# Full gathers of 128 rows, and one set of columns for layer 0's three terms

## The diff under test

The rows of all chunks are gathered in one list: 19 gathers of 128 rows and one of 64, in place of 24 of 104. A chunk's 312 rows now span three or four gathers, each stored as soon as it has landed (27 stores in place of 24). In layer 0, `z_hi` is multiplied with HI and with LO in two rounds of 200 columns, and with `z_lo` x HI all three terms are summed in the first 200 columns; the addition on VectorE is left out for the layer 0 passes.

```diff
--- before.py
+++ after.py
@@ -63,15 +63,34 @@
 assert FIELDS % 2 == 1 and PAIR_ROWS <= P
 
 
-GATHERS = 3
-GATHER_FIELDS = FIELDS // GATHERS
-GATHER = GATHER_FIELDS * CHUNK_BATCH
-assert GATHER_FIELDS * GATHERS == FIELDS and GATHER <= P
+OWN_ROWS = OWN * FIELDS
+CHUNK_ROWS = CHUNK_BATCH * FIELDS
+GATHERS = -(-OWN_ROWS // P)
+
+
+def gather_rows(g):
+    return min(P, OWN_ROWS - P * g)
+
 
 LAST_ROW = max(start + step * (TURNS - 1) + run + FIELDS - 2 for start, step, run in zip(STARTS, STEPS, RUNS))
-STORED_GATHERS = LAST_ROW // GATHER_FIELDS + 1
-COPIES, REST = divmod(STORED_GATHERS, GATHERS)
-X_ROWS = STORED_GATHERS * GATHER_FIELDS
+
+
+def store_parts(c):
+
+    first, end = CHUNK_ROWS * c, CHUNK_ROWS * (c + 1)
+    parts = []
+    for g in range(first // P, (end - 1) // P + 1):
+        start, stop = max(first, P * g), min(end, P * (g + 1))
+        row = (start - first) // CHUNK_BATCH
+        copies = 1 + (LAST_ROW - row) // FIELDS
+        parts.append((g, start - P * g, stop - P * g, start - first, copies))
+    return parts
+
+
+STORES = [store_parts(c) for c in range(CHUNKS)]
+X_ROWS = max(-(-(start + stop - begin) // CHUNK_BATCH) + FIELDS * (copies - 1)
+             for parts in STORES for _, begin, stop, start, copies in parts)
+assert X_ROWS > LAST_ROW
 assert X_ROWS >= max(groups * fields for groups, fields in zip(GROUPS, FIELD_TILES))
 
 LAYERS = 3
@@ -240,9 +259,9 @@
         bias = sb(whole, "bias", [P, LAYERS, 2])
         top1_bias = sb(whole, "top1_bias", [P, TOP1 // P])
         ident = sb(whole, "ident", [P, P])
-        all_ids = sb(whole, "all_ids", [P, CHUNKS + 1, GATHERS], I32)
-        table_rows = sb(whole, "table_rows", [P, CHUNKS, GATHERS], I32)
-        gathered = sb(whole, "gathered", [P, CHUNKS, GATHERS, DIM])
+        all_ids = sb(whole, "all_ids", [P, 2, GATHERS], I32)
+        table_rows = sb(whole, "table_rows", [P, GATHERS], I32)
+        gathered = sb(whole, "gathered", [P, GATHERS, DIM])
 
 
 
@@ -270,8 +289,7 @@
         y_mix = mix[(LAST - 3) % BANK_SLOTS][0:1, 0, 0:OWN]
 
         ids_loaded, table_rows_made = sem("ids_loaded"), sem("table_rows_made")
-        gathered_first = [sem(f"gathered_first{q}") for q in range(GATHERS)]
-        gathered_chunk = [sem(f"gathered_chunk{c}") for c in range(CHUNKS)]
+        rows_gathered = [sem(f"rows_gathered{g}") for g in range(GATHERS)]
         x_stored = [sem(f"x_stored{c}") for c in range(CHUNKS)]
         small_loaded, context_loaded = sem("small_loaded"), sem("context_loaded")
         raw_loaded = [sem(f"raw_loaded{n}") for n in range(len(PIECES))]
@@ -334,24 +352,14 @@
             engine.dma_start(mirror[0:PAIR_ROWS, first:first + count], w0_mirror[:, first:first + count]
                              ).then_inc(mirror_loaded[n], 16)
 
-        def store_rows(engine, c, q):
-
-            start = x_rows[c, q * GATHER_FIELDS, :]
-            copies = COPIES + (q < REST)
-            rows = bass.AP(tensor=start.tensor, offset=start.offset,
-                           ap=[[DIM, GATHER], [FIELDS * CHUNK, copies], [1, DIM]])
-            engine.dma_start(rows, gathered[0:GATHER, c, q:q + 1].to_broadcast([GATHER, copies, DIM])
-                             ).then_inc(x_stored[c], 16)
-
         def store_x(engine, c):
-            engine.wait_ge(gathered_chunk[c], 16 * GATHERS)
-            for q in range(GATHERS):
-                store_rows(engine, c, q)
-
-        def store_first(engine):
-            for q in range(GATHERS):
-                engine.wait_ge(gathered_first[q], 16)
-                store_rows(engine, 0, q)
+            for g, begin, stop, first, copies in STORES[c]:
+                engine.wait_ge(rows_gathered[g], 16)
+                start = x_rows[c, 0, :]
+                rows = bass.AP(tensor=start.tensor, offset=start.offset + DIM * first,
+                               ap=[[DIM, stop - begin], [FIELDS * CHUNK, copies], [1, DIM]])
+                engine.dma_start(rows, gathered[begin:stop, g:g + 1].to_broadcast([stop - begin, copies, DIM])
+                                 ).then_inc(x_stored[c], 16)
 
         def load_run(engine, c, n):
             start = x_rows[c, STARTS[n], :]
@@ -361,7 +369,7 @@
             engine.dma_start(place, rows).then_inc(pairs_loaded[c], 16)
 
         def load_pairs(engine, c, runs):
-            engine.wait_ge(x_stored[c], 16 * GATHERS)
+            engine.wait_ge(x_stored[c], 16 * len(STORES[c]))
             for n in runs:
                 load_run(engine, c, n)
 
@@ -419,9 +427,9 @@
                 load_hidden(g, 1, 2)
                 load_fields(g, 1, 0, FIELD_TILES[1], 2)
 
-            sp.dma_start(all_ids[0:GATHER], ids).then_inc(ids_loaded, 16)
+            sp.dma_start(all_ids[:], ids).then_inc(ids_loaded, 16)
             load_mirror(sp, W0_PIECES - 1)
-            store_first(sp)
+            store_x(sp, 0)
             store_x(sp, 1)
             load_pairs(sp, 0, (1,))
             for c in range(1, CHUNKS):
@@ -467,20 +475,14 @@
         def _(pool):
             pool.wait_ge(ids_loaded, 16)
 
-            pool.tensor_tensor(table_rows[0:GATHER], all_ids[0:GATHER, 0:CHUNKS, :],
-                               all_ids[0:GATHER, CHUNKS:CHUNKS + 1, :].to_broadcast([GATHER, CHUNKS, GATHERS]),
-                               ALU.add).then_inc(table_rows_made, 1)
+            pool.tensor_tensor(table_rows[:], all_ids[:, 0], all_ids[:, 1], ALU.add).then_inc(table_rows_made, 1)
             pool.wait_ge(table_rows_made, 1)
-
-            def gather(c):
-                for q in range(GATHERS):
-                    pool.indirect_dma_start(
-                        out=gathered[0:GATHER, c, q, :], out_offset=None, in_=table,
-                        in_offset=bass.IndirectOffsetOnAxis(ap=table_rows[0:GATHER, c, q:q + 1].bitcast(U32), axis=0),
-                    ).then_inc(gathered_chunk[c] if c else gathered_first[q], 16)
-
-            for c in range(CHUNKS):
-                gather(c)
+            for g in range(GATHERS):
+                rows = gather_rows(g)
+                pool.indirect_dma_start(
+                    out=gathered[0:rows, g, :], out_offset=None, in_=table,
+                    in_offset=bass.IndirectOffsetOnAxis(ap=table_rows[0:rows, g:g + 1].bitcast(U32), axis=0),
+                ).then_inc(rows_gathered[g], 16)
 
         @block.scalar
         def _(act):
@@ -668,7 +670,7 @@
             def finish_unit(k):
                 make_lo(k)
                 for p in range(LAST):
-                    if COPIED_AT[p] == k:
+                    if COPIED_AT[p] == k and PASSES[p][0] > 0:
                         add_main(p)
 
             for n in range(W0_PIECES):
@@ -726,6 +728,8 @@
 
 
                 parts = [(hi_made, z_hi, [LO, HI]), (lo_made, z_lo, [HI])]
+                if layer == 0:
+                    parts = [(hi_made, z_hi, [HI]), (hi_made, z_hi, [LO]), (lo_made, z_lo, [HI])]
                 for n, (made, part, halves) in enumerate(parts):
                     pe.wait_ge(made, k + 1)
                     for i in range(count):
@@ -767,7 +771,10 @@
                 if p == 0:
 
                     pe.wait_ge(small_loaded, 16 * 3)
-                pe.wait_ge(totals_made, p + 1)
+                if PASSES[p][0] == 0:
+                    pe.wait_ge(passes_copied, p + 1)
+                else:
+                    pe.wait_ge(totals_made, GRID_PASSES.index(p) + 1)
                 for b in range(BLOCKS):
                     for half in range(2):
                         last = pe.transpose(turned(p)[:, b, P * half:P * (half + 1)],
@@ -881,13 +888,15 @@
     shared["b_top2"] = np.ascontiguousarray(given("b_top2").reshape(TOP2 // P, P).T)
     shared["w_top3"] = np.ascontiguousarray(given("W_top3").reshape(TOP2 // P, P).T)
 
-    by_row = np.repeat(starts, CHUNK_BATCH).reshape(1, GATHERS, GATHER)
+    by_row = np.tile(np.repeat(starts, CHUNK_BATCH), CHUNKS)
     own = []
     for core in range(CORES):
         rows = slice(OWN * core, OWN * (core + 1))
-        by_chunk = given("ids")[rows].reshape(CHUNKS, CHUNK_BATCH, FIELDS).transpose(0, 2, 1).reshape(CHUNKS, GATHERS, GATHER)
+        by_chunk = given("ids")[rows].reshape(CHUNKS, CHUNK_BATCH, FIELDS).transpose(0, 2, 1).reshape(OWN_ROWS)
+        both = np.zeros((2, GATHERS * P), by_chunk.dtype)
+        both[:, :OWN_ROWS] = by_chunk, by_row
         own.append({
-            "ids": np.ascontiguousarray(np.concatenate([by_chunk, by_row]).transpose(2, 0, 1)),
+            "ids": np.ascontiguousarray(both.reshape(2, GATHERS, P).transpose(2, 0, 1)),
             "context_t": np.ascontiguousarray(given("dense_ctx")[rows].T.reshape(4, -1, OWN).transpose(1, 0, 2)),
         })
     return shared, own
```

## What the kernel has to compute

```python
e = jnp.stack([tbl_f[ids[:, f]] for f in range(39)], axis=1)   # x: (512, 39, 32)
hidden = x
for i in range(3):
    z = jnp.einsum('bmd,bnd->bmnd', x, hidden).reshape(B, -1, D)
    cur = relu(jnp.einsum('bcd,co->bod', z, Ws[i]) + bs[i][None, :, None])   # 200 outputs
    if i != 2:
        hidden, direct = cur[:, :100, :], cur[:, 100:, :]
    else:
        direct = hidden = cur
    finals.append(direct)
z = jnp.sum(jnp.concatenate(finals, axis=1), axis=-1)           # (512, 400)
h = jnp.concatenate([z, dense_ctx], axis=1)
h = relu(h @ W_top1 + b_top1)
h = relu(h @ W_top2 + b_top2)
y = h @ W_top3
```

## Where the time went without the edit

| | before |
|---|---|
| device time, median of 3 runs | 384.64 us (384.04 to 387.17) |
| the profiled execution's own time | 384.38 us |
| span in the profile, slowest core | 382.6 us (cores 378.9 to 382.6) |
| PE / DVE / ACT / POOL busy | 91% / 89% / 61% / 8% of the span |
| 36.0 to 69.2 us: PE, DVE busy | 25.74, 26.70 of 33.2 us, DMA share 0.74 |
| 69.2 to 91.5 us: PE, DVE busy | 18.97, 22.27 of 22.3 us, DMA share 0.92 |
| 91.5 to 110 us: PE, DVE busy | 18.49, 18.50 of 18.5 us, DMA share 0.60 |
| PE idle between its first matmul (21.6 us) and 91.5 us | 11.4 us |
| granted TensorE clock, mean of the core | 1.000 |

### One profiled run, no edit

The page is one execution under the profiler, slowest core; times in us unless marked ns, Lnnn a source line. Parts: engine busy times, 40 slices in busy tenths (PEclk is TensorE's granted clock), DMA queues, the critical chain, the costliest instruction groups (busy, mean ns, idle before and its releaser), DMA issues.

```text
span 382.6 us, 6048 instructions; the slowest of 8 cores (378.9 to 382.6 us)
## 1 busy us (share of the span) xinstructions
PE 347.5 (91%) x2359; PEld 342.2 (89%) x2359; DVE 341.6 (89%) x240; ACT 232.0 (61%) x645; POOL 29.5 (8%) x29
## 2 busy tenths in 40 slices
PE   0068977798999999999999999999999999999997
PEld 0068876787999999999999999999999999999997
DVE  1478698999999999999999999999999999999952
ACT  2233465775748594959495846566667676666642
POOL 4788200000000000000000000000000000000000
PEclk9999999999999999999999999999999999999999
DMA  7466669988486938585848282989582847380000
GB/s 215 102 134 139 144 190 252 273 245 254 102 204 170 251 110 219 153 213 149 220 131 232 66 231 73 232 203 222 141 198 82 205 104 183 103 184 2 0 2 0
DMA packets 26557, 60.55 MB, mean 158 GB/s; under 512 B 9170, under 2 KB 15646, under 8 KB 26426
## 3 DMA queue, kind: packets, MB, share of 16 engines
q1 hardware_dynamic: 22810, 55.92, 57.4%
q10 hardware_dynamic: 2952, 3.94, 3.4%
q0 software_dynamic: 768, 0.32, 0.9%
HBM read 57.78 MB, written 2.38 MB: 157 GB/s over the span
## 4 chain that ended last, share of the span: by engine, by line
PE 75%; DMA 7%; POOL 6%; DVE 5%; issue 3%; SPq 2%; POOLq 0%; ACT 0%; ACTq 0%
PE mix L733 71%; POOL gathered L477 6%; DMA fields<-x_rows 4%; DVE z_lo L659 2%; PE mix L773 2%; DMA x_rows<-gathered 2%; DVE z L652 1%; SPq L361 1%; DMA gathered<-table,table_rows 1%; DVE w_split L616 1%; PE mix L786 1%; DMA all_ids<-ids 1%; PE mix L752 1%; SPq L343 1%; PE mix L821 0%
## 5 line engine op out<-in xcount | busy, mean ns | idle before, releaser
L733 PE MATMUL mix<-w_split,z_hi 126*128 126x400 f32 (+2 forms) x1080 | 217.1, 350 | 22.2 <-ACT z_hi L497 22.1
L733 PEld LDWEIGHTS mix<-w_split,z_hi 126*128 126x128 f32 (+2 forms) x1080 | 192.3, 189 | 22.9 <-issue 21.6
L497 ACT ACTIVATE z_hi<-z 126x1792 fp32r<-126x1792 f32 (+4 forms) x95 | 135.8, 1432 | 101.2 <-DVE z L652 76.5
L659 DVE TENSOR_TENSOR z_lo<-z,z_hi 126x1792 fp32r<-126x1792 f32 (+4 forms) x95 | 160.2, 1690 | 0.8 <-ACT z_hi L497 0.8
L652 DVE TENSOR_TENSOR z<-fields,hidden 126x1792 f32<-126x1792 f32 (+3 forms) x81 | 145.2, 1793 | 6.2 <-PE mix L733 4.1
L733 PEld LDWEIGHTS mix<-w_split,z_lo 126*128 126x128 f32 (+2 forms) x1080 | 134.1, 192 | 12.8 <-DVE z_lo L659 12.6
L733 PE MATMUL mix<-w_split,z_lo 126*128 126x200 f32 (+2 forms) x1080 | 135.7, 275 | 9.3 <-DVE z_lo L659 9.3
L548 ACT ACTIVATE mix<-mix,bias 100x32 f32<-100x32 f32 x176 | 45.0, 258 | 0.0
L548 ACT ACTIVATION_READ_ACCUMULATOR mix<-mix,bias 100x1 f32 x176 | 36.5, 207 | 0.0
L477 POOL DMA_INDIRECT gathered<-table,table_rows x24 | 29.1, 1211 | 7.3 <-issue 7.0
L504 ACT ACTIVATE copied<-mix 128x400 f32<-128x400 f32 x23 | 11.6, 503 | 24.5 <-PE mix L733 24.5
(11 more groups left out here) (36 smaller groups left out, 47.8 us busy)
## 6 DMA issues: line engine op xcount, KB each, us to landing
fields<-x_rows SPq DMA_DIRECT2D x16, 882.0 KB
fields<-x_rows SPq DMA_DIRECT2D x16, 756.0 KB
fields<-x_rows SPq DMA_DIRECT2D x16, 640.0 KB, 13.0
hidden<-hidden_rows SPq DMA_DIRECT2D x16, 252.0 KB
pairs<-x_rows SPq DMA_DIRECT2D x7, 351.0 KB
w_raw<-w SPq DMA_DIRECT2D x4, 600.0 KB, 13.1
w_raw<-w SPq DMA_DIRECT2D x3, 700.0 KB, 14.4
hidden<-hidden_rows SPq DMA_DIRECT2D x16, 128.0 KB, 11.0
```

Source lines behind the costliest of these rows:

```text
L497: act.activation(z_hi[slot_of(k)][area(k)], z[slot_of(k)][area(k)], ACT.Copy).then_inc(hi_made, 1)
L659: dve.tensor_tensor(z_lo[slot_of(k)][area(k)], z[slot_of(k)][area(k)], z_hi[slot_of(k)][area(k)].bitcast(F32), ALU.subtract).then_inc(lo_m ...
L733: mm = pe.matmul(place[:, b, 0:len(halves) * MIX], part[slot_of(k)][rows, place_of(k) + i, P * b:P * (b + 1)], w[layer][rows, halves[0]:ha ...
```

## Measured

Slower: a run takes 1.9% more time than it did.

| | before | after |
|---|---|---|
| device time, median | 384.34 us (382.9 to 387.17, 4 runs) | 392.18 us (391.54 to 393.61, 4 runs) |
| ratio to before, 95% interval | | 1.0193 (1.0159 to 1.0227) |
| span of the profiled execution, slowest core | 382.6 us | 390.7 us |
| TensorE idle before the gapless stretch | 11.4 us (21.6 to 91.5) | 1.4 us (23.3 to 99.8) |
| start of the gapless stretch | 91.51 us | 99.80 us |

The change made the kernel 1.9% slower.

What follows compares the result with a forecast made beforehand. The time was taken to end when TensorE's gapless stretch can begin, held back by gathers, SyncE's loads and the layer 1 fields with VectorE behind them. -3.8 - 1.0 + 0.2 = -4.6 us, from 384.6 to 380.0 us, range 377.8 to 383.4.

Steps and rivals of the forecast that it cites:

- TensorE's extra work in layer 0: Layer 0 matmuls: two of 200 columns cost 0.022 us more, 2.4 us over 112 tiles, hidden save perhaps 0.2 us.
- The gathers: GpSimd gathers ahead of the chain's store: 18 needed, not 21, 4.6 us earlier, less 0.8 us: 3.8 us saved.
- The rival: GpSimd gathers: cost follows rows, 18 take as long as 21 did, only additions saved, 383.5 us; chance one in four.
- The two additions behind the fields: VectorE, behind the layer 1 fields on the chain: two additions of 0.49 us go away, saving 1.0 us.
- The way to end slower: Gather cost following rows, plus TensorE's extra 2.4 us in full as the limit of layer 0: 386 us; slower by over 1%: 0.03.

Runs made afterwards that it cites:

- the layer 0 part alone: Kernel before with three rounds of 200 columns into one set of columns in layer 0, no VectorE additions, 24 old gathers; 394.39 us, ratio 1.0216.
- two rounds alone: Kernel before with layer 0 z_hi multiplied in two rounds of 200 columns, the second into the other 200; additions and old gathers stay; 397.35 us, ratio 1.0352.

## Review

### Why the prediction was wrong

The main cause of the slowdown: TensorE ran at half its rate for about 35 us. The change gives it only 200-column matmuls at the start of layer 0, and on them it stayed at its slower rate from the first matmul at 23.3 us to about 59 us, with 0.214 us per matmul instead of 0.111 us. With the new layer 0 rounds alone, on the old gathers, the kernel took 394.4 us against 385.7 us; with the whole change except that the first three of the eight layer 0 passes kept their 400-column matmuls and their additions, it took 380.2 us against 384.6 us. The runs do not part the fewer columns from the additional weight load that every narrow matmul brings.

**TensorE's extra work in layer 0, judged at 2.4 us and hidden in 11.4 us of idle time: this step failed.** Two matmuls of 200 columns in place of one of 400 were to cost 0.022 us more, 112 times. I took the cost of a 200-column matmul, 0.109 us, from a stretch in which TensorE already ran at the faster rate, and multiplied it over a stretch in which the change itself keeps it at the slower one. The term was mis-sized sevenfold. From the two traces: the gapless stretch starts 8.3 us later, 11.4 - 1.4 = 10.0 us of idle time are used up, and TensorE starts 1.7 us later, so its work until then grew by 8.3 + 10.0 - 1.7 = 16.6 us. The sum of its parts comes near this: 158 matmuls up to 59 us (three passes of 42, and 32 of the fourth) at 0.214 - 0.111 = 0.103 us too much make 16.3 us, and the splitting 2.4 us; the slow opening that the kernel before had as well comes off, (2.81 - 1.57) + (1.43 - 0.87) = 1.8 us by its first 16 matmuls: 16.9 us, an estimate.

**The gathers, judged to give 3.8 us: the size was right, its working only in part.** With the 20 gathers of 128 rows and their stores as the only change the kernel took 380.5 us against 385.7 us, ratio 0.988 (0.984 to 0.992), and both the landing of the layer 1 fields and the gapless stretch came 4.2 us earlier. I had reckoned with three gathers of 1.52 us fewer ahead of the store on the chain, less 0.8 us, and with a landing of the fields as long as before. The gather that this store needs did start 5.2 us earlier (29.94 instead of 35.10 us), but SyncE's own issues then set the pace, and the load of the fields was issued only 2.7 us earlier, at 52.43 instead of 55.12 us. The other 1.5 us came from a landing of 12.57 us instead of 14.08 us, which I had not foreseen: that the sum comes near 3.8 us is in part luck. The rival, that a gather's cost follows its rows (for which I gave 383.5 us; 384.6 - 1.0 is 383.6), fell: 1.43 to 1.52 us with its gap for 128 rows, 1.52 us for 104. The Trainium skill, page "DMA: Bandwidth & Descriptors", section "Anatomy of one DMA — SWDGE (gpsimd) path", says that one "can emit a lot of descriptors before the incremental cost shows up"; by the middle values of a gather's busy time, 0.94 us for 128 rows and 0.98 us for 104, the traces agree. In the full change this gain went off the critical path: TensorE had become the limit of layer 0, and the fields waited for it.

**The two additions behind the fields, judged at 1.0 us: right in the chain, too small to prove in the time.** In the changed kernel the second layer 1 product comes 9.3 us later than before the change and the gapless stretch 8.3 us. With the 200-column rounds but all additions kept, the median core spanned 391.3 us, with the additions left out 389.1 us. With the additions left out in five of eight passes the ratio is 0.9869 against 0.988 with all of them kept, and the intervals overlap.

**The way to end slower was named, with the wrong size.** I had put the strongest way at 386 us: TensorE becomes the limit of layer 0, with its 2.4 us in full. It did become the limit; the size was that of the failed step.

### What to carry to other kernels

Before taking a matmul's cost from a profile, look at which rate the engine had where the row was read, and ask whether the change alters what brings it to that rate: narrower matmuls at the start of a kernel can keep TensorE at half rate for tens of microseconds while every view shows it busy. Compare start-to-start times of the same shape early and late; the granted clock alone would have hidden this. If narrow matmuls are wanted, let a few passes of wide ones go first: three of eight passes were enough in the four executions tried, while 48 unused wide matmuls ahead left the rate to fall in 20 of 48 core executions; why the two differ is open. Try the change with and without them, since idle time that seems to cover a small extra cost can be eaten by a rate.

### What the runs showed of the hardware that I had not expected

- The granted clock reads 1.00 from the first instruction, through openings that run at the slower rate (0.35 us per 400-column matmul for the first 2.8 us before the change, and 33 us after). It showed 0.50 only after the rate had once risen and fallen again. The Trainium skill, page "TensorE: Matmul & The Clock Gate", section "Seeing it yourself", warns that such clock events have been "observed to be unreliable"; this case agrees with it, and the start-to-start times were the thing to go by.
- In all eight cores of the changed kernel the slow rate ended within about 4 us after the start of the first four transposes of layer 0, which came at 54.0 to 56.6 us, and not before; the 200-column matmuls behind them ran at the faster rate. It was the same on all cores with the layer 0 part alone and with two rounds alone (transposes at 53.9 to 60.4 us). That the transposes raise it was not tried.
- With 48 unused 400-column matmuls ahead, the stream of 200-column matmuls kept the faster rate in 28 of 48 core executions and lost it in 20, by the mean granted clock (0.99 and up, or 0.976 and below). Three of the 20 have a trace: on one the fall followed stalls of 1.3 and 1.2 us within a round, on the other two no stall before it was longer than 0.8 us. With 400-column matmuls a fall heals quickly: with the new gathers alone, one core fell after a wait of 1.6 us and was back at the faster rate some 3 us later. In its timeline (start us, us, instructions), the transposes and the next 8 matmuls are slow, those at 52.09 fast again:

```profile
47.86 1.05 PE L735 MATMUL mix<-w_split,z_lo 117*128 117x200 f32 x6 [1.58 <-DVE z_lo L661]
48.71 1.05 PE L775 MATMUL mix<-ident,copied 128*100 128x128 f32 x4
49.42 2.84 PE L735 MATMUL mix<-w_split,z_hi 117*128 117x400 f32 x8
52.09 1.04 PE L735 MATMUL mix<-w_split,z_lo 117*128 117x200 f32 x8
52.97 1.29 PE L735 MATMUL mix<-w_split,z_hi 117*128 117x400 f32 x6
```

- Why the falls came on one die only, in all six executions with the matmuls ahead, stays open.
